# A decoder layer with experts: attention and experts without a block around them, an exit branch taken by each engine alone, sums gathered first, key maxima in thirds

**Trace summary.** One profiled execution on the slowest core, in us unless ns is written; L12 is line 12 of the kernel. 1 busy time (PEld: TensorE's weight loads), 2 busy tenths in 40 slices (PEclk: granted clock), 3 DMA queues, 4 the chain that ended last, 5 costly groups with the idle time before them and its releaser, 6 DMA issues.

```text
span 489.5 us, 17619 instructions
## 1 busy us (share of the span) xinstructions
PE 437.9 (89%) x7905; PEld 329.9 (67%) x7905; DVE 213.7 (44%) x461; ACT 265.4 (54%) x328; POOL 68.2 (14%) x75
## 2 busy tenths in 40 slices
PE   4678786799999999999999999999997999999990
PEld 1256554377667766776677667766665898999990
DVE  2799826254434443444344434441456431111223
ACT  1044333666667666677666766676437534433440
POOL 0977200000000000000000000101040005022000
PEclk9699878899999999999999999999997999999997
DMA  8300001010121021202120122002100003111001
GB/s 246 127 1 2 0 1 64 2 64 5 65 66 67 4 66 65 67 3 67 65 67 3 65 67 65 5 3 91 44 1 1 1 7 125 44 43 44 1 0 42
DMA packets 6955, 21.62 MB, mean 44 GB/s; under 512 B 1001, under 2 KB 3314, under 8 KB 6882
## 3 DMA queue, kind: packets, MB, share of 16 engines
q1 hardware_dynamic: 6882, 20.51, 12.8%
HBM read 20.05 MB, written 0.46 MB: 42 GB/s over the span
## 4 chain that ended last, share of the span: by engine, by line
PE 62%; DVE 15%; ACT 4%; issue 3%; DVEq 0%; ACTq 0%
PE ps L814 13%; PE ps L1472 11%; PE ps L830 11%; PE ps L1454 8%; PE ps L674 8%; PE ps L683 6%; DVE k_max L981 6%; PE ps L555 3%; DVE k_t L689 2%; DVE values L693 2%; ACT probs L971 2%; DVE acc L1635 1%; DVE xt L577 1%; ACT hid L1537 1%; PE ps L844 1%
## 5 line engine op out<-in xcount | busy, mean ns | idle before, releaser
L971 ACT ACTIVATE probs<-ps,shift 125x896 f32<-125x896 f32 x192 | 179.5, 1005 | 86.9 <-PE ps L814 86.9
L814 PE MATMUL ps<-q_own,k_t 32*125 32x224 f32 x1536 | 94.9, 375 | 3.2 <-ACT probs L971 3.1
L814 PEld LDWEIGHTS ps<-q_own,k_t 32*125 32x125 f32 x1536 | 66.4, 184 | 39.6 <-ACT probs L971 30.3
L830 PEld LDWEIGHTS ps<-probs,values 125*32 125x32 f32 x3072 | 75.2, 110 | 20.7 <-issue 15.1
L830 PE MATMUL ps<-probs,values 125*32 125x168 f32 (+1 forms) x3072 | 85.8, 260 | 0.2 <-ACT probs L971 0.2
L1537 ACT ACTIVATE hid<-ps,b 128x512 f32<-128x512 f32 (+1 forms) x72 | 43.3, 635 | 49.7 <-PE ps L1454 49.6
L1472 PE MATMUL ps<-contexts_or_experts,hid 128*128 128x128 f32 x504 | 59.3, 275 | 2.2 <-DVE acc L1635 1.8
L1472 PEld LDWEIGHTS ps<-contexts_or_experts,hid 128*128 128x128 f32 x504 | 58.4, 192 | 3.1 <-issue 2.0
L689 DVE TENSOR_SCALAR k_t<-ps,bias 128x500 f32<-128x500 f32 x45 | 33.2, 739 | 54.8 <-PE ps L674 54.8
L683 PE MATMUL ps<-wts,contexts_or_experts 128*32 128x128 f32 (+1 forms) x1536 | 51.1, 274 | 4.2 <-DVEq L1046 4.2
L1454 PE MATMUL ps<-xt_part,w_part 128*128 128x512 f32 (+1 forms) x216 | 50.4, 384 | 2.6 <-ACT hid L1537 2.6
(11 more groups left out here) (130 smaller groups left out, 309.7 us busy)
## 6 DMA issues: line engine op xcount, KB each, us to landing
contexts_or_experts<-in_ctx_t SPq DMA_DIRECT2D x16, 750.0 KB, 4.2
contexts_or_experts<-in_experts SPq DMA_DIRECT2D x9, 512.0 KB, 3.1
const<-in_constants SPq DMA_DIRECT2D x1, 738.0 KB, 5.3
mask_rows<-in_mask SPq DMA_DIRECT2D x1, 656.2 KB, 10.3
xt<-in_x_t SPq DMA_DIRECT2D x2, 224.0 KB, 3.0
xn<-in_x SPq DMA_DIRECT2D x1, 448.0 KB, 8.1
wts<-in_w_t SPq DMA_DIRECT2D x1, 384.0 KB, 4.5
out<-y_cross SPq DMA_DIRECT2D x1, 256.0 KB, 2.3
```

Source lines behind the costliest of these rows:

```text
L814: last = nc.tensor.matmul(ps[0:KW, bank, at:at + GW], k_t[u][rows_, t * KW:(t + 1) * KW], q_own[u][rows_, :, :].rearrange("p h s -> p (h s ...
L830: last = nc.tensor.matmul(ps[32 * g:32 * g + 32, OUT_BANK, at:at + w], values[u][0:KW, t, VC * h:VC * h + 32], probs[j % 2][0:KW, bank, fi ...
L971: nc.scalar.activation(probs[j % 2][0:KW, 2 * pair:2 * pair + 2, :], ps[0:KW, 2 * pair:2 * pair + 2, 0:2 * GW], ACT.Exp, bias=shift[u][0:K ...
```

**Old kernel.**

| what | value |
|---|---|
| measured, median of 3 | 486.45 us |
| the profiled execution's own time | 491.14 us |
| its span in the profile | 489.5 us |
| PE busy | 437.9 us (89%) |
| DVE busy | 213.7 us (44%) |
| ACT busy | 265.4 us (54%) |
| PE's share of the chain that ended last | 62% |
| DVE's share of the chain that ended last | 15% |
| `DVE k_max L981` in that chain | 6% |

**Computes.**

```python
x = _layernorm(x + attn(x, Wq..Wo, slopes))                 # x: (16, 56, 128)
x = _layernorm(x + xattn(x, ctx, ctx, mask, Wq..Wo))        # ctx: (16, 1500, 128), mask: (1, 1, 56, 1500)
x = _layernorm(x + ffn(x, shared, router, experts))
# xattn: q = Q@Wq.T+bq, k = K@Wk.T+bk, v = V@Wv.T+bv; softmax(q@k.T/sqrt(8) + mask) @ v; @Wo.T + bo
# ffn:   comb = the two largest of softmax(xf@router_w.T + router_b), divided by their sum
#        gelu(xf@w1.T+b1)@w2.T+b2 for the shared FFN, plus comb[:, e] * the same for each expert e (128 -> 512 -> 128)
```

**Patch.**

- Attention and experts are no longer inside a block; the engines' streams stand directly in the program. Each engine waits for the flag (`flag_ready`), loads it and branches at its own end, and the wait for the two output stores stands behind the branch.
- The maximum over 1500 keys becomes three maxima over 500, each right behind the evacuation of its piece, and one over the three.
- For the second part the sums are gathered ahead of the turning products and the numerators behind them, and the reciprocal waits for the sums alone.
- The last down product (shared expert, second part, three tiles) writes three PSUM banks and is released tile by tile. The last normalization's moments are taken tile by tile there, and the first part's four tiles are normalized on GpSimd (POOL).

```diff
 
             def take(self, dve, num_bank, den_bank):
 
-                dve.wait_ge(self.summed, 2)
-
+                dve.wait_ge(self.summed, 1)
                 inv = xt[:, self.cols]
                 nc.vector.reciprocal(inv, ps[:, den_bank, 0:self.n]).then_inc(self.inv_ready, 1)
                 dve.wait_ge(self.inv_ready, 1)
+                dve.wait_ge(self.summed, 2)
                 nc.vector.tensor_tensor(att[:, self.cols], ps[:, num_bank, 0:self.n], inv, ALU.mult)\
                          .then_inc(self.num_ready, 1)
                 dve.wait_ge(self.num_ready, 1)
...
                 nc.scalar.activation(self.std[:, a:z], self.mv[:, a:z, 1], ACT.Sqrt, bias=eps[:, 0:1])\
                          .then_inc(self.std_ready, 1)
 
-            def apply(self, dve, part):
+            def inverse(self, dve, part):
                 a, z = PARTS_OF_X[part]
                 dve.wait_ge(self.std_ready, part + 1)
                 nc.vector.reciprocal(self.rstd[:, a:z], self.std[:, a:z]).then_inc(self.rstd_ready, 1)
                 dve.wait_ge(self.rstd_ready, part + 1)
-                for t in range(a, z):
-                    nc.vector.tensor_scalar(self.target[:, t, :], self.y[:, t, :],
-                                            self.mv[:, t, 0:1], self.rstd[:, t:t + 1],
-                                            ALU.subtract, ALU.mult).then_inc(self.normal_ready, 1)
+
+            def tile_apply(self, eng, t):
+                return eng.tensor_scalar(self.target[:, t, :], self.y[:, t, :], self.mv[:, t, 0:1],
+                                         self.rstd[:, t:t + 1], ALU.subtract, ALU.mult)
+
+            def apply(self, dve, part):
+                self.inverse(dve, part)
+                for t in range(*PARTS_OF_X[part]):
+                    self.tile_apply(nc.vector, t).then_inc(self.normal_ready, 1)
 
         class Projection:
 
...
                         body(8 * i + n, n % 2)
 
             def vector(dve):
-                def largest_k(u):
-                    nc.vector.tensor_reduce(k_max[:, :], k_t[u][:, :], AX.X, ALU.max,
-                                            apply_absolute_value=True).then_inc(kmax_ready, 1)
+                def largest_k(u, n):
+
+                    nc.vector.tensor_reduce(k_max3[:, n:n + 1], k_t[u][:, n * KC:(n + 1) * KC], AX.X, ALU.max,
+                                            apply_absolute_value=True).then_inc(kmax3_ready, 1)
 
                 def bound_terms(b):
 
+                    dve.wait_ge(kmax3_ready, NKC * (b + 1))
+                    nc.vector.tensor_reduce(k_max[:, :], k_max3[:, :], AX.X, ALU.max).then_inc(kmax_ready, 1)
                     dve.wait_ge(kmax_ready, b + 1)
                     nc.vector.tensor_scalar(terms[:, :], c("head"), k_max[:, 0:1],
                                             q_max[:, bass.ds(b, 1)], ALU.mult, ALU.mult)\
...
                 first.take_product(dve, 0, 0)
                 first.norm.apply(dve, 0)
                 first.take_product(dve, 1, 1)
-                dve.wait_ge(k0_ready, NKC)
-                largest_k(0)
+                for n in range(NKC):
+                    dve.wait_ge(k0_ready, n + 1)
+                    largest_k(0, n)
                 take_q(0)
                 largest_q(0, FULL)
                 dve.wait_ge(qmax_ready, 1)
...
                     k_evacuate(u, n, PROJ_BANK).then_inc(k_ready, 1)
                     dve.wait_ge(k_ready, 3 * b + 1 + n)
                     dve.sem_inc(bank_read, 1)
+                    largest_k(u, n)
 
                 def take_v(b, u, n):
                     dve.wait_ge(proj_done, 6 * b + 4 + n)
@@ -1050,7 +1067,6 @@
                         take_k(0, 1, 0)
                     for n in (1, 2):
                         take_k(b, 1 - u, n)
-                    largest_k(1 - u)
                     bound_terms(b + 1)
                     if isinstance(b, int) and b == 0:
                         take_v(0, 1, 0)
...
+            return Engines(sync, gpsimd, tensor, scalar, vector, flag_ready), (q_own, k_evacuate, spread_q)
...
                     sp.wait_ge(down_done, item(1, e - 3) + 1)
                     sp.dma_start(w_exp[e % 3], experts[e]).then_inc(expert_in[e % 3], 16)
                 for part, (a, z) in enumerate(PARTS_OF_X):
-                    sp.wait_ge(last_norm.normal_ready, z)
+                    sp.wait_ge(last_norm.normal_ready if part else part0_normal, z - a)
+                    if again and part == 0:
+                        sp.wait_ge(ffn.first_stored, 32)
                     sp.dma_start(out[a * P:z * P].rearrange("(t p) d -> p t d", p=P), y[:, a:z, :])\
-                      .then_inc(stored, 16)
-                sp.wait_ge(stored, 32)
+                      .then_inc(stored if again else ffn.first_stored, 16)
+                if again:
+                    sp.wait_ge(stored, 32)
...
                 x_lo(1)
                 for e in range(3, NE):
                     split_w1(e, e % 3, e // 3)
+                pool.wait_ge(last_norm.rstd_ready, 1)
+                for t in range(*PARTS_OF_X[0]):
+                    last_norm.tile_apply(nc.gpsimd, t).then_inc(part0_normal, 1)
...
                     if isinstance(e, int) and e == 0:
                         pe.wait_ge(acc_start, part + 1)
                     else:
-                        pe.wait_ge(acc_done, nth if isinstance(e, int) and e < 3 else nth - 1)
+                        pe.wait_ge(acc_done, last_sum(part, e) + 1)
+                    very_last = (part, e) == (1, NE - 1)
                     for t in range(a, z):
+                        to = ps[:, 5 + t - a, 0:P] if very_last else ps[:, 4 + part, (t - a) * P:(t - a + 1) * P]
                         for f in range(FC):
-                            last = nc.tensor.matmul(ps[:, 4 + part, (t - a) * P:(t - a + 1) * P],
-                                                    hid[r][:, f, t * P:(t + 1) * P],
+                            last = nc.tensor.matmul(to, hid[r][:, f, t * P:(t + 1) * P],
                                                     w_exp[r][:, W2_AT + f * P:W2_AT + (f + 1) * P],
                                                     start=(f == 0), stop=(f == FC - 1))
-                    last.then_inc(down_done, 1)
+                        if very_last:
+                            last.then_inc(last_tiles, 1)
+                    if not very_last:
+                        last.then_inc(down_done, 1)
 
                 if again:
                     second.multiply(0, 4)
+                gather_b.multiply(1, 6)
+                second.turn(pe, 0, 7)
                 gather_b.multiply(0, 5)
-                second.turn(pe, 0, 7)
-                gather_b.multiply(1, 6)
                 pe.wait_ge(small_in, 48)
                 logits(0)
                 up(0, 0, 0)
...
                     add(1, e)
                 for e in range(3, NE):
                     for part in range(2):
-                        add(part, e)
-                        if e == NE - 1:
-                            dve.wait_ge(acc_done, item(part, e) + 1)
-                            last_norm.moments(dve, part)
-                            if part == 0:
-
-                                last_norm.apply(dve, 0)
-                last_norm.apply(dve, 1)
+                        if (part, e) != (1, NE - 1):
+                            add(part, e)
+                done = item(0, NE - 1) + 1
+                dve.wait_ge(acc_done, done)
+                last_norm.moments(dve, 0)
+                for t in range(*PARTS_OF_X[1]):
+                    nth = t - PARTS_OF_X[1][0] + 1
+                    if nth == NT - PARTS_OF_X[1][0]:
+                        last_norm.inverse(dve, 0)
+                    dve.wait_ge(last_tiles, nth)
+                    nc.vector.scalar_tensor_tensor(
+                        out=acc[:, t, :], in0=ps[:, 4 + nth, 0:P], scalar=comb[:, t, NE - 1:NE],
+                        in1=acc[:, t, :], op0=ALU.mult, op1=ALU.add).then_inc(acc_done, 1)
+                    dve.wait_ge(acc_done, done + nth)
+                    last_norm.tile_stats(t)
+                last_norm.aggregate(dve, 1)
+                last_norm.inverse(dve, 1)
+                for t in range(*PARTS_OF_X[1]):
+                    last_norm.tile_apply(nc.vector, t).then_inc(last_norm.normal_ready, 1)
 
...
             ffn = FeedForward(ffn_memory)
             cross, shared = cross_attention(lasting, tensors(stage), ffn)
             experts_mixed = feed_forward(ffn, again=False)
-            with nc.Block() as block:
-                @block.sync
-                def _(sp):
-                    cross.sync(sp)
-                    experts_mixed.sync(sp)
-
-                @block.gpsimd
-                def _(pool):
-                    cross.gpsimd(pool)
-                    experts_mixed.gpsimd(pool)
-
-                @block.tensor
-                def _(pe):
-                    cross.tensor(pe)
```

(50 more changed lines are left out.)

**Estimate beforehand.** The prediction took PE to bound steady cross attention and most of the experts' part, and DVE the end. Gains of 4.2 + 2.5 + 1.1 + 2.5 = 10.3 us took 486.45 to 476.0 us, range 471.0 to 480.5 us.

**Effect.** The edit saved 2.7% of the run time.

The changed kernel takes 472.52 us (median of 4 runs, 472.02 to 473.37) against 486.04 us for the kernel before beside it; the ratio is 0.9725 with a 95% interval of 0.9683 to 0.9766. On 486.45 us that is 13.4 us less. The two profiled spans differ by more, 489.5 to 471.3 us, since 2.8 us of self-attention, which the change does not touch, are also missing: its stage ends at 71.20 us before and at 68.40 us after, and the granted clock from 40 us to that end was 0.84 before and 1.00 after.

| kernel | output projection after self-attention starts | gathering of the second part starts | last sums (first part) start | span ends |
|---|---|---|---|---|
| before | 71.20 | 357.52 | 475.16 | 489.5 |
| after | 68.40 | 348.61 | 461.36 | 471.3 |
| difference of the stretch that ends there | -2.8 | -6.1 | -4.9 | -4.4 |

What follows compares the result with a forecast made beforehand.

Steps and rivals of the forecast that it cites:

- Cross attention: Steady part of cross attention: PE's whole 4.2 us wait for the PSUM bank is gained by taking the maximum in thirds.
- the wrong piece: Cross attention: the fourth projected piece waits for its bank until DVE takes third key piece, key maximum and first value piece.
- VectorE's added work would fall into its slack: Cross attention: the DVE time added by the split maxima falls into DVE's slack, so the whole 4.2 us is gained.
- The way to the experts: Passage to the experts: the 2.56 us reciprocal runs beside the numerators' 2.75 us of products; what follows starts 2.5 us earlier.
- the rest of the experts' part: Experts, beyond the earlier start and the end: bound by PE and keeps its length.
- The exit: After the last normalization, 7.2 us to the span's end: flag load and branch run beside the store, 2.5 us gained.
- The tail: End, on DVE's path: four tiles (1.11 us) move to POOL, last three sums taken as tiles arrive; 1.1 us gained.
- the four terms: Cross attention 4.2, passage to the experts 2.5, DVE's end 1.1 and exit 2.5 us, together 10.3 us.
- The slower outcome of 489 us: Whole kernel: code-fetch stalls, POOL collisions and a wait for ACT eat all gains; slower by over 0.5% had chance 0.02.

**Why the prediction was right in its sign and range, and wrong in its sizes.**

**The outcome and its main cause.** The time fell from 486.45 us to about 473 us, 13.4 us by the ratio of 0.9725. Taken alone on the kernel before, the maxima in thirds brought 7.7 us (ratio 0.9841), the sums gathered first 3.9 us (0.9919), the streams without the block 3.6 us (0.9925) and the new tail nothing (1.0008). The parts add up to 14.9 us, which agrees with 13.4 us within their intervals. So the main cause, about half of the sum, is the key maximum: in one piece it kept VectorE 1.7 us between two releases of the PSUM bank through which TensorE projects, and TensorE waited for that bank once a sequence.

**Cross attention: right mechanism, too small.** The prediction took the wait that the profile puts down to TensorE, 4.2 us in 14 waits, as the whole price, and this is the term that it mis-sized most. With the maxima in thirds alone, cross attention took 7.2 us less by the trace and the kernel 7.7 us less by the runs; the distance between two sequences fell from 16.39 to 15.86 us. The missing part is an overlap. Without a wait, a group of products starts 0.19 us before the group ahead of it has ended; behind the wait it started 0.33 us after that end, so each of the 14 waits cost 0.5 us and not 0.3 us. The products themselves did not run slower (1.08 against 1.06 us). The weight loads' own row came nearer (6.3 us waited for the same instruction of VectorE, in 14 times). The prediction also named the wrong piece: it is not the fourth projected piece of a sequence that waits, but the fifth, the second of the values, for VectorE to empty the bank of the fourth. That VectorE's added work would fall into its slack was right: the maxima took it 32.1 instead of 27.4 us, and in the loop TensorE waited for none of them.

**Splitting was needed, not just another place.** With the maximum left whole and moved behind the first value piece, the kernel took 488.96 us, ratio 1.0029, and two sequences stayed 16.33 us apart: TensorE then waited 5.4 us for the same bank, one step later.

**The way to the experts: a term put at nothing.** The prediction counted 2.5 us for the reciprocal that now runs beside TensorE's products. That part came as said: the second up product starts 2.5 us earlier, counted from the start of the gathering. It had kept the rest of the experts' part at its length, and this step failed: before, TensorE idled for 2.59 us while the first gelus were late, and its clock was then granted at half (0.50 of full speed, 1.2 GHz, from 371 to 376 us), so the second up product took 5.46 us. With the earlier start it waits 0.45 us, the clock stays full and the product takes 3.00 us. The lower clock was in all five traces with the old order (4.39 to 5.46 us) and in none of the three with the new one. The Trainium skill says in "TensorE: Matmul & The Clock Gate", section "Why this matters for your kernels", that long enough gaps in which PE idles between bursts of matmuls put it back to the lower clock. The traces here agree in kind, with one idle time of 2.59 us ahead of each of the five slow products.

**The exit: right direction, too small.** 2.5 us were estimated for the load of the flag and the branch beside the store. Without the block alone the kernel took 483.31 us against 487.83 us, 3.6 us less by the ratio, and the trace's distance from the last tile to the end fell from 7.2 to 2.4 us. The step that was too small is the price of what stood behind the last store. Before, 5.5 us followed the last written byte; without the block 0.4 us did. Entering without a block changed nothing: the stretch of cross attention took 286.45 against 286.32 us.

**The tail: wrong.** 1.1 us was counted for handing four tiles to GpSimd and taking the last product tile by tile. Alone it brought nothing, 488.51 against 488.68 us, and in its trace the end, from the last sums on, grew from 14.3 to 15.1 us. The step that failed is the price of the moved work: what took VectorE 1.1 us took GpSimd 3.2 us (795 ns a tile), so the first store, which had left while VectorE still worked, left with the second behind GpSimd's last tile. With these tiles back on VectorE in the changed kernel, in its wait for the square root, the end was 9.4 us long instead of 9.9 us; with the old tail and no block it was 9.6 us. VectorE's own gain was real (1.0 us in the changed kernel), and the stores' later departure took it back.

By the runs of the single parts the four terms are 7.7, 3.9, 3.6 and -0.4 us, where 4.2, 2.5, 2.5 and 1.1 us had been counted; 10.3 us were forecast and 13.4 us came. Three terms were too small by 6 us together, and the fourth, too large by 1.5 us, took some of that back; that the forecast came as near as 3 us is in part this luck. The slower outcome of 489 us, with stalls on fetched code, was not seen.

**What to carry to other kernels.**

Where several pieces pass through one buffer, look for the longest undivided instruction of the engine that empties it between two releases, and split it into the waits that engine has anyway; moving it whole only moves the wait. Price a wait of TensorE by the distance of two loop rounds, or by the weight loads' idle time, and look whether its clock falls behind it. Before work at the end of a kernel is given to another engine, take that engine's time for this operation from a row, and ask which store it holds back.

**What the runs showed of the hardware.**

- Normalizing a tile of 128x128 float32 from SBUF to SBUF took VectorE 341 ns in the earlier normalizations and GpSimd 795 ns (788 to 865 ns) in the changed kernel. While both did it at once, VectorE's own three tiles took 353 to 470 ns in the changed kernel, but 339 to 345 ns, no more than alone, in the kernel before with the new tail. The Trainium skill describes in "SBUF — State Buffer", section "Who interferes with whom", a pair of SBUF ports that VectorE and GpSimd share. Whether the longer tiles of the one trace come from these ports is not shown, since the same overlap cost nothing in the other.
- The block's end, the load of a flag and the branch behind it cost 4.8 us here when they stood behind the last store: from the last tile to the end of the span it was 7.2 us, and 2.4 us in the same kernel without the block, with the wait for the stores behind the branch.
- The half clock around one wait of 2.59 us was not equally long in each execution: over the 5 us behind the wait the granted clock was 0.50 in three traces, 0.66 and 0.69 in two others.
- A wait of TensorE cost more than its own length: 0.33 us of waiting took 0.53 us from a loop round, since a group of matmuls that need not wait starts 0.19 us before the one ahead has ended.
